# Two transformer blocks on eight cores: a new warm-up, wider first modulation, x in halves, and a new order of all parts

**Profiler page.** How to read it: one execution, slowest core, us unless ns; L and a number is a source line. 1 busy time by engine, 2 the same in 40 slices (tenths; PEclk the granted TensorE clock), 3 DMA queues, 4 the chain that set the end, 5 groups by cost and what they waited for, 6 DMA issues and landing times.

```text
span 117.6 us, 2866 instructions; the slowest of 8 cores (116.5 to 117.8 us)
## 1 busy us (share of the span) xinstructions
PE 102.6 (87%) x926; PEld 86.3 (73%) x926; DVE 86.2 (73%) x353; ACT 69.0 (59%) x246; POOL 35.8 (30%) x71
## 2 busy tenths in 40 slices
PE   4999999999999579778799799889699799798980
PEld 4999988877986459646688799658599586665640
DVE  0441589887874999999999999997516519969820
ACT  4005149968972265696663499930256613999940
POOL 4030032970210215499732715412320001210010
PEclk9999999999999999999999999999999999999997
DMA  1999999999999816300000000000000000000002
GB/s 47 220 268 308 317 278 279 201 286 307 314 346 336 320 64 90 78 15 8 0 0 0 0 6 6 0 0 0 6 0 0 0 0 0 0 6 0 0 0 89
DMA packets 5085, 12.32 MB, mean 105 GB/s; under 512 B 776, under 2 KB 1360, under 8 KB 4944
## 3 DMA queue, kind: packets, MB, share of 16 engines
q1 hardware_dynamic: 4928, 11.89, 35.7%
q10 hardware_dynamic: 144, 0.26, 0.6%
HBM read 11.89 MB, written 0.27 MB: 103 GB/s over the span
## 4 chain that ended last, share of the span: by engine, by line
PE 53%; DVE 31%; ACT 8%; issue 3%; POOL 1%; DVEq 0%; POOLq 0%; ACTq 0%
PE bank L1198 9%; DVE left L1011 7%; PE bank L1317 6%; PE bank L1326 6%; PE bank L1272 6%; DVE left L1001 5%; PE bank L1308 5%; PE bank L1105 5%; DVE top L1006 5%; DVE top L996 4%; ACT probs L787 4%; PE bank L1292 3%; PE bank L1190 3%; PE bank L1126 3%; ACT h_t_S L743 2%
## 5 line engine op out<-in xcount | busy, mean ns | idle before, releaser
L787 ACT ACTIVATE probs<-bank,minus_max 128x128 f32<-128x128 f32 x80 | 26.3, 398 | 6.4 <-DVE left L1001 4.6
L649 POOL TENSOR_TENSOR ln_rstd<-ln_var,minus_half 128x1 f32<-128x1 f32 x10 | 5.6, 560 | 44.0 <-DVE ln_var L918 43.9
L1105 PE MATMUL bank<-ident 128*128 128x128 f32 x94 | 15.9, 321 | 2.4 <-POOL ident L632 1.6
L1105 PEld LDWEIGHTS bank<-ident 128*128 128x128 f32 x94 | 14.1, 227 | 3.7 <-POOL ident L632 1.6
L1317 PE MATMUL bank<-h_t_S,w_m 128*128 128x128 f32 x128 | 15.0, 277 | 1.7 <-ACT h_t_S L743 1.7
L1317 PEld LDWEIGHTS bank<-h_t_S,w_m 128*128 128x128 f32 x128 | 14.5, 192 | 2.2 <-issue 2.0
L1272 PE MATMUL bank<-ident,probs 128*128 128x128 f32 x96 | 14.1, 277 | 2.0 <-DVE probs L1017 1.2
L743 ACT ACTIVATE h_t_S<-bank,mod_all 128x128 f32<-128x128 f32 x16 | 6.5, 453 | 12.4 <-PE bank L1167 12.3
L1272 PEld LDWEIGHTS bank<-ident,probs 128*128 128x128 f32 x96 | 10.6, 141 | 4.1 <-issue 2.6
L809 ACT COPY probs_t<-bank 128x512 f32<-128x512 f32 x20 | 11.5, 659 | 0.9 <-PE bank L1272 0.9
L787 ACT ACTIVATION_READ_ACCUMULATOR probs<-bank,minus_max 128x1 f32 x48 | 11.8, 247 | 0.0
(11 more groups left out here) (125 smaller groups left out, 204.6 us busy)
## 6 DMA issues: line engine op xcount, KB each, us to landing
w_m<-in_w_m1a SPq DMA_DIRECT2D x1, 1024.0 KB, 20.0
w_m<-in_w_m1b SPq DMA_DIRECT2D x1, 1024.0 KB, 22.6
w_m<-in_w_m SPq DMA_DIRECT2D x1, 1024.0 KB, 21.2
bias_rows<-in_bias_rows SPq DMA_DIRECT2D x1, 640.0 KB, 11.7
w_qkv<-in_w_qk_S SPq DMA_DIRECT2D x1, 512.0 KB, 7.2
w_kv_X<-in_w_kv_X SPq DMA_DIRECT2D x1, 512.0 KB, 8.9
w_mods_X<-in_w_mods_X SPq DMA_DIRECT2D x1, 512.0 KB, 11.0
w_mods_C<-in_w_mods_C SPq DMA_DIRECT2D x1, 512.0 KB, 15.1
```

Of the source, the lines that this page charges most:

```text
L787: e = nc.scalar.activation(probs[:, n, i], src[i], ACT.Exp, bias=minus_max[:, n, i:i + 1], accum_out=None if k == "X" else sums[:, n, at:a ...
L1105: nc.tensor.matmul(d[:, 0:P], ident[:], ident[:], start=True, stop=True)
```

**Old kernel.**

| what | value |
| --- | --- |
| median time of 2 runs | 121.08 us (120.85 to 121.32) |
| the profiled execution, its own time | 120.22 us |
| its spans, by core | 116.5 to 117.8 us |
| mean granted TensorE clock, by core | 0.971 to 0.996 |
| busy on the page's core: TensorE, VectorE, ScalarE, GpSimd | 87%, 73%, 59%, 30% |
| chain that ended last: TensorE, VectorE, ScalarE | 53%, 31%, 8% |
| row maxima of a score bank, VectorE, line 962 | 16 times, mean 680 ns |
| products of the identity, line 1105 | 94 instructions, 15.9 us busy |

**Computes.**

```python
def _L0_xcond_ref(x, mod, context, ...):           # x (16,128,256), mod (16,256), context (16,128,256)
    m = jax.nn.silu(mod) @ w_ada + b_ada           # 9 pieces of 256: shift, scale, gate x 3
    h = _ln(x) * (1 + sc_msa) + sh_msa             # "S"
    x = x + _self_attn(h, ...) * g_msa             # 16 heads of 16
    h = _ln(x) * (1 + sc_mca) + sh_mca             # "X"
    x = x + _topk_cross_attn(h, context, ...) * g_mca   # softmax over the 16 largest of 128 scores
    h = _ln(x) * (1 + sc_mlp) + sh_mlp             # "M"
    x = x + _swiglu(h, ...) * g_mlp                # hidden 1024
    return x

def _L1_xcond_ref(x_q, x_kv, t_vec, ...):          # "L" (queries) and "C" (context)
    xq, xkv = _ada_ln(x_q, t_vec, ...), _ada_ln(x_kv, t_vec, ...)
    return x_q + attention(xq, xkv) @ Wp + bp

x = _L0_xcond_ref(x, cond_1024, ctx_1024, ...)
x = _L1_xcond_ref(x, ctx_1024, cond_1024, ...)
```

**Patch.** The first modulation writes 128 columns for each of its four blocks (the two samples repeated 64 times) in place of 2, into the same bank, and its reader takes the first two of each. The warm-up is 10 products of a tile of ones, which VectorE fills before anything else, in place of 7 products of the identity. The load of x is two loads, one for each sample, and the second goes behind two other loads. The gates of X are always sent out before those of M. All numbers of DUE are new: sample 0 now leads in every stage where sample 1 led before in most, and the `idle` parts are others (52 products in place of 40, without the warm-up). One more wait guards the second use of a buffer; it does nothing with this order.

```diff
-WARM = 7
+WARM = 10
-SP_LOADS = ("cond", "x", "mods S 1", "cols", "qk S", "v S", "ctx", "rows S", "gate biases", "gate S", "out S", "kv X",
+SP_LOADS = ("cond", "x 0", "mods S 1", "cols", "x 1", "qk S", "v S", "ctx", "rows S", "gate biases", "gate S", "out S", "kv X",
...
 DUE = {
...
-    "stats S": (5430, 6175,),
+    "stats S": (4774, 7270,),
...
-    "k S 0": (9465, 10797,),
+    "k S 0": (9582, 10914,),
-    "k S 1": (18416, 9909,),
+    "k S 1": (10470, 25214,),
-    "score S 0": (19891, 12573,),
+    "score S 0": (13134, 27219,),
-    "max S 1": (21310, 15391,),
+    "max S 1": (14553, 28638,),
-    "max S 2": (21910, 14190,),
+    "max S 2": (15153, 31455,),
-    "pcopy_dve S 3": (29290, 20125,),
+    "pcopy_dve S 3": (22213, 33945,),
-    "onorm S 1": (30718, 22586,),
+    "onorm S 1": (24283, 40720,),
-    "add S": (32546, 26094,),
+    "add S": (25446, 42929,),
-    "stats X": (32998, 26546,),
+    "stats X": (26222, 44302,),
-    "top 1": (58434, 33743,),
+    "top 1": (35742, 54810,),
-    "top 2": (59202, 42611,),
+    "top 2": (34974, 55578,),
-    "add X": (73054, 54880,),
+    "add X": (57587, 74759,),
-    "add M": (90614, 76810,),
+    "add M": (79042, 92676,),
-    "add L": (107388, 102586,),
+    "add L": (105384, 109294,),
...
-    "idle 1": (6093, 7884, 50127, 100556,),
-    "idle 3": (8506,),
-    "idle 15": (38237,),
-    "idle 2": (45547, 47845, 58904,),
-    "idle 6": (56819, 91761,),
+    "idle 5": (5329,),
+    "idle 7": (7675,),
+    "idle 1": (38239,),
+    "idle 2": (41831, 52477,),
+    "idle 6": (44738,),
+    "idle 3": (49698, 61277,),
+    "idle 15": (57226,),
+    "idle 8": (93266,),
 }
...
+        warm = probs_t[:, B - 1, H - 1]
...
-            "x": (x[:], a["x"], x_loaded), "ctx": (ctx_in[:], a["ctx"], ctx_loaded),
+            **{f"x {n}": (x[:, n], a["x"][:, n], x_loaded[n]) for n in range(B)}, "ctx": (ctx_in[:], a["ctx"], ctx_loaded),
...
-            for i, k in sorted(enumerate("XM"), key=lambda ik: NTH[f"gate_out {ik[1]}", 0]):
+            for i, k in enumerate("XM"):
...
+            nc.vector.memset(warm, 1.0).then_inc(warm_ready, 1)
             dve.wait_ge(cond_step, 1)
...
-                                            d[:, 0:NMOD * B].rearrange("p (m b) -> p m b", m=NMOD),
+                                            d[:].rearrange("p (m b) -> p m b", m=NMOD)[:, :, 0:B],
...
-            pe.wait_ge(ident_ready, 1)
-
-            def idle_products(d, count):
-
-                for _ in range(count):
-                    nc.tensor.matmul(d[:, 0:P], ident[:], ident[:], start=True, stop=True)
-
-            idle_products(bank[BANKS - 1], WARM)
+            def idle_products(d, t, count):
+
+                for _ in range(count):
+                    nc.tensor.matmul(d[:, 0:P], t, t, start=True, stop=True)
+
+            pe.wait_ge(warm_ready, 1)
+            idle_products(bank[BANKS - 1], warm, WARM)
+            pe.wait_ge(ident_ready, 1)
...
-                        e = nc.tensor.matmul(d[:, B * m:B * m + B], w_mods["S"][:, c, P * m:P * m + P],
-                                             silu_c[:, c, 0:B], start=(c == 0 and m == 0), stop=(c == CK - 1),
+                        e = nc.tensor.matmul(d[:, P * m:P * m + P], w_mods["S"][:, c, P * m:P * m + P],
+                                             silu_c[:, c, 0:B].unsqueeze(1).broadcast_to([P, P // B, B]), start=(c == 0 and m == 0), stop=(c == CK - 1),
```

More of the change, by code:

```diff
@@ L61 @@
 BANKS = 8
-WARM = 7
-SP_LOADS = ("cond", "x", "mods S 1", "cols", "qk S", "v S", "ctx", "rows S", "gate biases", "gate S", "out S", "kv X",
+WARM = 10
+SP_LOADS = ("cond", "x 0", "mods S 1", "cols", "x 1", "qk S", "v S", "ctx", "rows S", "gate biases", "gate S", "out S", "kv X",
             "mods X", "q X", "rows", "gate X", "out X", "mods C", "kv L", "mods M", "m1a", "m1b", "gate M", "m2",
             "mods L", "q L", "out L")
-LOADS = tuple(w for w in SP_LOADS if w not in ("cond", "cols", "rows S", "rows", "gate biases", "x", "ctx"))
+LOADS = tuple(w for w in SP_LOADS if w not in ("cond", "cols", "rows S", "rows", "gate biases", "x 0", "x 1", "ctx"))
 ACT_LOADS = ("mods S 0",)
@@ L71 @@
 DUE = {
[L72 to L98, removed]
-    "stats S": (5430, 6175,),
[L100 to L104, removed]
-    "stats X": (32998, 26546,),
-    "rstd X": (33906, 27454,),
@@ L107 @@
[L107 to L131, removed]
-    "k S 0": (9465, 10797,),
-    "k_out S 0": (10140, 11995,),
-    "q S 1": (11241, 11685,),
-    "q_out S 1": (11901, 12345,),
-    "k S 1": (18416, 9909,),
-    "k_out S 1": (19250, 10584,),
-    "v S": (22398, 15777,),
@@ L139 @@
-    "v_out S": (24187, 17210,),
-    "score S 0": (19891, 12573,),
[L141 to L145, removed]
-    "max S 1": (21310, 15391,),
[L147 to L153, removed]
@@ L154 @@
-    "value S 0": (29389, 23746,),
-    "onorm S 0": (30131, 24521,),
-    "max S 2": (21910, 14190,),
[L157 to L162, removed]
-    "pcopy_dve S 3": (29290, 20125,),
[L164 to L168, removed]
@@ L169 @@
-    "onorm S 1": (30718, 22586,),
-    "out S": (31451, 24999,),
-    "add S": (32546, 26094,),
[L172 to L193, removed]
-    "top 1": (58434, 33743,),
[L195 to L212, removed]
-    "top 2": (59202, 42611,),
-    "negate 2": (60640, 43819,),
-    "exp X 2": (63795, 44834,),
@@ L216 @@
[L216 to L241, removed]
-    "add X": (73054, 54880,),
[L243 to L282, removed]
-    "iturn L 1": (105442, 98238,),
-    "icopy L 1": (105772, 98600,),
-    "value L 1": (105553, 99270,),
-    "onorm L 1": (106295, 100262,),
-    "out L": (106292, 101491,),
-    "add L": (107388, 102586,),
-    "upa 0": (79303, 60063,),
-    "upb 0": (77527, 65976,),
-    "tanh 0": (81295, 62149,),
@@ L292 @@
-    "half_b 0": (79519, 68308,),
-    "swish 0": (82494, 69971,),
-    "glu 0": (83212, 70772,),
-    "down 0": (84631, 72673,),
-    "upa 1": (82855, 64200,),
-    "upb 1": (81079, 62424,),
-    "tanh 1": (84847, 66981,),
-    "half_b 1": (83071, 65388,),
-    "swish 1": (86046, 69256,),
-    "glu 1": (86764, 72013,),
-    "down 1": (88203, 74400,),
-    "gated": (90162, 76359,),
-    "add M": (90614, 76810,),
-    "first_mods_out": (7519,),
-    "cols": (6920,),
-    "first_mods 0": (5185,),
@@ L308 @@
-    "first_mods 1": (6505,),
-    "idle 1": (6093, 7884, 50127, 100556,),
-    "idle 3": (8506,),
-    "idle 15": (38237,),
-    "idle 2": (45547, 47845, 58904,),
-    "idle 6": (56819, 91761,),
+    "mods X": (19396,),
+    "mods_copy X": (21706,),
+    "mods_turn X": (22456,),
+    "mods_out X": (22813,),
+    "mods M": (36117,),
+    "mods_copy M": (36844,),
+    "mods_turn M": (38108,),
+    "mods_out M": (39204,),
+    "mods L": (43324,),
+    "mods_copy L": (44191,),
+    "mods_turn L": (44608,),
@@ new lines @@
+    "mods_out L": (69669,),
+    "mods C": (25658,),
+    "mods_copy C": (26384,),
+    "mods_turn C": (27108,),
+    "mods_out C": (27674,),
+    "gate S": (14389,),
+    "gate_out S": (16354,),
+    "gbias S": (19015, 18338,),
+    "gate X": (40440,),
+    "gate_out X": (41960,),
+    "gbias X": (49902, 46931,),
+    "gate M": (37735,),
+    "gate_out M": (39280,),
+    "gbias M": (53812, 48004,),
+    "wgate S": (17117, 19693,),
+    "wgate X": (48682, 54490,),
+    "stats S": (4774, 7270,),
@@ new lines @@
+    "rstd S": (5682, 8178,),
+    "norm S": (6302, 8798,),
+    "turn S": (7433, 9360,),
+    "mod S": (8228, 9801,),
+    "pre S": (20913, 22092,),
+    "stats X": (26222, 44302,),
+    "rstd X": (27130, 45210,),
+    "norm X": (27750, 46130,),
+    "turn X": (28474, 46692,),
+    "mod X": (29258, 47132,),
+    "pre X": (51664, 50986,),
+    "stats M": (58688, 75211,),
+    "rstd M": (59596, 76119,),
+    "norm M": (60473, 76739,),
+    "turn M": (61035, 78358,),
+    "mod M": (61476, 78799,),
@@ new lines @@
+    "pre M": (60970, 77235,),
+    "stats L": (79494, 93128,),
+    "rstd L": (80402, 94036,),
+    "norm L": (81022, 95073,),
+    "turn L": (86863, 95635,),
+    "mod L": (88078, 96076,),
+    "pre L": (81519, 95570,),
+    "stats C": (11478, 12557,),
+    "rstd C": (12386, 13465,),
+    "norm C": (13302, 14085,),
+    "turn C": (16115, 24128,),
+    "mod C": (28572, 27887,),
+    "cturn": (11358, 12024,),
+    "ccopy": (11799, 12489,),
+    "q S 0": (11580, 12690,),
+    "q_out S 0": (12239, 13349,),
@@ new lines @@
+    "k S 0": (9582, 10914,),
+    "k_out S 0": (10256, 12223,),
+    "q S 1": (10026, 12246,),
+    "q_out S 1": (10685, 12905,),
+    "k S 1": (10470, 25214,),
+    "k_out S 1": (11144, 25888,),
+    "v S": (16337, 26244,),
+    "v_out S": (17554, 27340,),
+    "score S 0": (13134, 27219,),
+    "score S 1": (13761, 27846,),
+    "max S 0": (15754, 29238,),
+    "exp S 0": (18032, 34554,),
+    "pturn S 0": (19983, 36704,),
+    "pcopy_act S 0": (20773, 37367,),
+    "max S 1": (14553, 28638,),
@@ new lines @@
+    "exp S 1": (15291, 29943,),
+    "pturn S 1": (17201, 32667,),
+    "pcopy_dve S 1": (17888, 33345,),
```

(170 more changed lines are left out.)

**Estimate beforehand.** The prediction took TensorE to bound the head, where the change acts first. It summed 1.25 + 0.5 = 1.75 us gained there and 0.5 us lost to the new order: 121.1 - 1.75 + 0.5 = 119.8 us, range 117.0 to 122.8 us.

**After the run.** New time over old: 1.0326, so slower.

| what | before | changed |
| --- | --- | --- |
| median time | 120.72 us (119.99 to 121.87, 10 runs) | 125.0 us (123.4 to 125.95, 11 runs) |
| ratio | 1 | 1.0326, 95% interval 1.0284 to 1.0369 |
| the profiled execution, its own time | 120.22 us | 125.18 us |
| its spans, by core | 116.5 to 117.8 us | 118.7 to 123.4 us |
| GpSimd waits for a reload of the gates, by core | none on any core | 1.5 to 4.6 us on every core |

The account below looks back on a forecast made before the run.

Parts of the forecast that it names:

- The slow pace of the head would go: Head, first projections on TensorE: 14 products at the later pace take 1.94 us, not 3.19, a gain of 1.25 us.
- an earlier start: Head, first projections: loading x in halves and shorter modulation products may give some 0.5 us.
- Most of it should arrive at the end: TensorE runs on from the head to 36.6 us, so most of the head's 1.75 us reaches the end.
- The new order would take back 0.5 us: Sample 1's trailing self attention moves into VectorE's full stretches (37 to 57, 64 to 76 us), costing about 0.5 us.
- The rival of a slower kernel: Four row maxima and copies of trailing self attention fall into full VectorE stretches: +4 us, 123.8 us; slower by over 2%: 0.15.

**Why the prediction was wrong.**

The prediction was 119.8 us (117.0 to 122.8), some 1.3 us less than before; the kernel takes 125.0 us, 3.3% more than before.

**The main cause.** The gates of the cross attention (X) and of the MLP (M) make a trip through DRAM: stored, then loaded to all partitions. The new order makes X's gate rows at 45 us where they were made at 28 us, sends M's behind them by the new fixed rule, and puts GpSimd's first product with M's gates in front of the gating of X's output weights. GpSimd runs its queue in order, so it stands until M's reload lands at 55.6 us; VectorE (2.6 us on the slowest core, up to 1.8 us on the others) and TensorE stand behind it, in the top-16 stage. With the trip left out (the gates loaded from an input) and all else as changed, the kernel took 1.0002 of the time before in place of 1.0326; with nothing but that one GpSimd product moved back, 1.0054; with nothing but the two trips exchanged, 1.013.

**The slow pace of the head would go: right, but one core's gain was taken for all.** The prediction took 1.25 us for the pace of the first projections and 0.5 us for an earlier start, both from one core. The two rows behind the 1.25 us overlap by two products, yet the term comes out on that core, core 2: its 28 products took 4.78 us before and 3.55 us with the new head alone (the warm-up of ones, 128 columns and x in halves, on the old numbers), 1.23 us less. Over the eight cores they took 4.39 us in the mean before, so there the pace gives 0.84 us. The earlier start came on core 2 of the changed kernel (10.29 us, from 11.05), but not as a gain of the head on all: in the mean of the cores these products begin at 10.8 us before and at 10.9 us with the new head alone. The 28 products on core 2, before and with the new head alone:

```profile
11.05 4.78 PE L1198 MATMUL bank<-h_t_S,w_qkv 128*128 128x128 f32 x28
```

```profile
11.23 3.55 PE L1203 MATMUL bank<-h_t_S,w_qkv 128*128 128x128 f32 x28
```

Before the change the first score products, which follow, begin at 14.15 to 15.77 us over the eight cores, 15.1 us in the mean; five cores were late and three were not. After it they begin at 13.76 to 14.82 us, 14.2 us in the mean. So the changed kernel's head gained 0.9 us, not 1.75, and about that much reached the end with the new head alone and the trip left out (ratio 0.9925). The lines of core 6 and core 2 before the change, whose score products begin 1.6 us apart:

```profile
14.15 1.15 PE L1212 MATMUL bank<-k_bd_S,q_t 32*128 32x256 f32 x16
```

```profile
15.76 1.15 PE L1212 MATMUL bank<-k_bd_S,q_t 32*128 32x256 f32 x16
```

**"Most of it should arrive at the end": this step failed.** With the new head and the old numbers the kernel took 1.0022 of the time before (0.997 to 1.0074), and with the trip left out as well 0.9925: the trip took the gain. With the trip, GpSimd on the slowest core stood 2.6 us for gates, and on no core did it before the change. The gates come back when the queue of weights lets them; a faster core meets them sooner and waits.

**The new order would take back 0.5 us: this step failed.** It priced only VectorE's work that moves into its full stretches, and never asked when GpSimd's inputs arrive. The new numbers, with the fixed rule of sending, cost 1.0326 - 1.0022, or 3.0% (3.7 us): about 0.8% (0.9 us) remain without the trip, and the other 2.3% are the trip. Where the remainder arises the traces suggest, though no run isolates it: the leading sample's self attention ends 2.9 us sooner (27.32 us against 30.19), but its first maximum of the top-16 stage comes only 0.1 us sooner; in between TensorE does other parts, products for the last stage among them. The first maxima before, then after:

```profile
37.86 1.67 DVE L996 MAX8 top<-bank 128x8 f32<-128x128 f32 x8
```

```profile
37.72 1.68 DVE L1004 MAX8 top<-bank 128x8 f32<-128x128 f32 x8
```

**The rival of a slower kernel: near the time, by another mechanism.** It put four row maxima of the trailing self attention into VectorE's full stretches, for 123.8 us. They lie between 31.06 and 34.9 us, ahead of the top-16 stage, and from 55 to 60 us VectorE is not full but idle for more than half. That its time came near the 125.0 us is luck.

**What the diff held and was not weighed.** Two lines hold most of the outcome: the loop that always sends X's gates first, beside numbers by which M's are ready first (`gate_out M` 39280, `gate_out X` 41960), and the number that puts M's product ahead of X's gating on GpSimd (`gbias M` 48004 for sample 1, `wgate X` 48682 for sample 0).

**What to carry to other kernels.**

When an order changes, list for each in-order queue the first instruction that needs a transfer, and compare the landing time with the moment the queue gets there; an instruction that nothing needs soon may hold all those behind it. A fixed rule of sending belongs together with the order of the consumers. Look for a slow pace on all cores, not only on the profiled one, before it is taken for a gain of the slowest-core time.

**What the runs showed of the hardware that was not expected.**

A store of 1 KB can be as slow as all that stands in its queue: before the change X's rows were issued at 28.33 us, behind the weights, the last of which landed at 42.7 us, and the reload that waits for the rows could go only at 42.97 us. With the queue empty the same store let its reload go 1.44 us after its own issue (45.55 to 46.99 us), and M's, issued while X's 256 KB were coming in, 4.5 us after (47.39 to 51.85 us). The Trainium skill, page "DMA: Bandwidth & Descriptors", section "Queues, rings and completion order", states that each DMA engine consumes descriptors in ring order; the trace agrees, with these 14.6 us from 28.33 to 42.97 us.

The granted clock reads 1.00 from the first window of the kernel before, while 14 instructions of its warm-up take 3.36 us there, 240 ns each, and 26 of the same shape take 3.07 us, 118 ns each, at 43.81 us. So the record reads the same beside two paces that differ by a factor of two, and in the head the pace of like products is worth reading beside it. The Trainium skill, page "TensorE: Matmul & The Clock Gate", section "Seeing it yourself", warns that the clock's events in a trace have been seen to be unreliable; this trace agrees, as far as one reading for 240 and 118 ns shows it.
